# Layer 3: the eight-bit products write integers, ScalarE turns them into bf16, and the row scale is read from PSUM

**Profile.** How to read it: one execution, slowest core, us unless ns; L and a number is a source line. 1 busy time by engine, 2 the same in 40 slices (tenths; PEclk the granted TensorE clock), 3 DMA queues, 4 the chain that set the end, 5 groups by cost and what they waited for, 6 DMA issues and landing times. The chain is left out here.

```text
span 1449.0 us, 19630 instructions
## 1 busy us (share of the span) xinstructions
PE 1237.2 (85%) x6170; PEld 957.7 (66%) x6170; DVE 1044.9 (72%) x2037; ACT 586.0 (40%) x1048; POOL 387.4 (27%) x314
## 2 busy tenths in 40 slices
PE   1889999999999999774478899999929899999985
PEld 1567676776767677653257788888927777777763
DVE  6768686869696967252958865555455899999886
ACT  2133343444434344432544455555624333344331
POOL 3130404041313231202234233333131231333211
PEclk9989999999999999877569999999968999999997
DMA  4322121212121102000121111110042222212100
GB/s 137 108 59 73 44 74 58 73 58 73 58 73 58 61 28 74 15 1 25 59 88 59 58 59 59 58 58 30 1 117 62 66 76 73 72 34 64 33 16 29
DMA packets 55590, 84.06 MB, mean 58 GB/s; under 512 B 13004, under 2 KB 45788, under 8 KB 51188
## 3 DMA queue, kind: packets, MB, share of 16 engines
q1 hardware_dynamic: 48608, 75.12, 16.8%
q10 hardware_dynamic: 6932, 8.30, 1.7%
HBM read 74.75 MB, written 8.65 MB: 58 GB/s over the span
## 5 line engine op out<-in xcount | busy, mean ns | idle before, releaser
L1444 DVE TENSOR_TENSOR hid_lo<-hid,hid_hi 128x512 fp32r<-128x512 f32 x128 | 93.5, 735 | 100.2 <-ACT hid_hi L1346 99.9
L1916 PE MATMUL bank<-hc_part,taps 128*128 128x512 f32 x576 | 153.5, 415 | 1.5 <-ACT s L1651 1.3
L1285 PE MATMUL bank<-w2hi,hid_hi 128*128 128x256 f32 x512 | 130.2, 287 | 4.3 <-ACT hid_hi L1346 4.3
L1345 ACT ACTIVATE hid<-bank 128x512 f32<-128x512 f32 x128 | 76.5, 597 | 139.5 <-PE bank L1268 139.5
L1916 PEld LDWEIGHTS bank<-hc_part,taps 128*128 128x128 f32 x576 | 110.9, 197 | 29.5 <-issue 3.2
L1285 PE MATMUL bank<-w2lo,hid_hi 128*128 128x256 f32 x512 | 128.7, 284 | 0.0
L745 PE MATMUL bank<-hg_part,wproj 128*128 128x512 f32 x384 | 117.0, 441 | 8.3 <-DVE hg_part L586 4.9
L413 ACT ACTIVATE hid<-bank 128x512 f32<-128x512 f32 x64 | 38.2, 596 | 197.0 <-PE bank L745 193.9
L1285 PEld LDWEIGHTS bank<-w2hi,hid_hi 128*128 128x128 f32 x512 | 98.1, 192 | 15.4 <-ACT hid_hi L1346 7.6
L745 PE MATMUL bank<-du_part,wfc 128*128 128x512 f32 x384 | 107.7, 423 | 0.2 <-DVE mean_r L602 0.2
L745 PE MATMUL bank<-xa_part,w 128*128 128x512 f32 x384 | 101.0, 402 | 4.5 <-DVE xa_part L721 4.2
(11 more groups left out here) (254 smaller groups left out, 2797.4 us busy)
## 6 DMA issues: line engine op xcount, KB each, us to landing
w1raw<-in_L_ffn_w SPq DMA_DIRECT2D x8, 1024.0 KB, 5.3
w2raw<-in_L_ffn_w SPq DMA_DIRECT2D x8, 1024.0 KB, 4.8
w1e<-in_L_ffn_w SPq DMA_DIRECT2D x8, 1024.0 KB, 4.8
w2e<-in_L_ffn_w SPq DMA_DIRECT2D x8, 1024.0 KB, 4.8
places_b<-places SPq DMA_DIRECT2D x32, 256.0 KB, 4.4
xc<-in_xp SPq DMA_DIRECT2D x32, 129.0 KB, 2.2
xu<-in_xp SPq DMA_DIRECT2D x32, 128.0 KB, 2.3
xd<-in_xp SPq DMA_DIRECT2D x32, 128.0 KB, 2.2
```

What stands on the lines that cost most here:

```text
L1285: nc.tensor.matmul(sums_of(place, i), hid_hi[:, g % 2, i * P:(i + 1) * P], wpart[:, c, :], start=c == 0 and i % 2 == 0 and wpart is w2hi, ...
L1345: nc.scalar.activation(hid[:, g % 2, :], bank[g % 2][:], ACT.Gelu_apprx_tanh)
L1444: nc.vector.tensor_tensor(hid_lo[:, g % 2, :], hid[:, g % 2, :], hid_hi[:, g % 2, :].bitcast(F32), ALU.subtract).then_inc(lo_ready, 1)
L1916: return nc.tensor.matmul(out, lhsT, rhs, start=start, stop=stop)
```

**Old kernel.**

| what | value |
|---|---|
| median of three runs | 1454.3 us |
| profiled execution: its own time | 1451.06 us |
| profiled execution: its span | 1449.0 us |
| TensorE (PE) busy over the span | 1237.2 us, 85% |
| VectorE (DVE) busy | 1044.9 us, 72% |
| ScalarE (ACT) busy | 586.0 us, 40% |
| GpSimd (POOL) busy | 387.4 us, 27% |
| mean granted TensorE clock | 0.927 |

**Computes.**

```python
# layer 3, conditioning: low-rank adapter, residual, layer norm
h = relu(hidden @ w1 + b1); x = hidden + (h @ w2 + b2)
normed = (x - mean(x)) * rsqrt(var(x) + 1e-05) * gamma + beta
# layer 3, feed-forward
def act_quant(x):
    scale = 127.0 / jnp.clip(jnp.max(jnp.abs(x), axis=-1, keepdims=True), 1e-05)
    return jnp.clip(jnp.round(x * scale), -128, 127) / scale
h = bit_linear(normed, w1)          # act_quant of the input, ternary weights, 256 -> 1024
h = depthwise_conv1d(h, conv_w, conv_b)   # three taps along the tokens
h = jax.nn.silu(h)
out = bit_linear(h, w2)             # act_quant of the hidden row, ternary weights, 1024 -> 256
# layer 2, router: t = x A^T (rank), scores = x' @ gate_w with x' = t B^T + emb
```

**Patch.** In the tail of layer 3 all eight products run on VectorE, read the scale straight from `bank[5]` and write int32 over `s`; ScalarE copies each integer chunk to bf16 `q2`. The copy of the scale to `rb2` is gone. The second product now waits for all eight products first, as it overwrites `bank[5]`. The eight-bit input is handled likewise: one VectorE instruction per tile writes integers, and ScalarE scales them back. In layer 2's router (run in the rounds of layers 0 and 1), eight small products against an identity and the gate become four against one joint matrix.

```diff
 # GpSimd
-            def times_scale(o, c):
-                pool.wait_ge(rb2_ready, o + 1)
-                nc.gpsimd.tensor_tensor(s[:, c, :], s[:, c, :], rb2[:], ALU.mult).then_inc(pr2_ready, 1)
 # ScalarE
+            def eight_bit_hidden(b, c):
+                act.wait_ge(sr_ready, HC * b + c + 1)
+                nc.scalar.copy(q2[:, c, :], s[:, c, :].bitcast(I32)).then_inc(q2_ready, 1)
+
+            def dequantized_input(f):
+                for i in range(TILES):
+                    act.wait_ge(xi_ready, TILES * f + i + 1)
+                    nc.scalar.activation(u[:, i, :], u[:, i, :].bitcast(I32), ACT.Copy, scale=small[:, 6, i:i + 1]).then_inc(xq_ready, 1)
...
-                    act.wait_ge(rb2_done, o + 1)
-                    nc.scalar.copy(rb2[:], bank[5][:]).then_inc(rb2_ready, 1)
+                    eight_bit_hidden(o, 0)
                     gate(b, 0)
+                    eight_bit_hidden(o, 1)
                     upper_results(f + 1, 1)
                     gate(b, 1)
                     upper_hidden(b, 3)
+                    eight_bit_hidden(o, 2)
...
                     gate(b, 2)
                     upper_hidden(b, 4)
+                    eight_bit_hidden(o, 3)
+                    eight_bit_hidden(o, 4)
                     gate(b, 3)
                     upper_hidden(b, 5)
+                    for c in range(5, HC):
+                        eight_bit_hidden(o, c)
...
+                    dequantized_input(f)
 # VectorE
             def eight_bit_input(f):
                 for i in range(TILES):
-                    step(nc.vector.tensor_scalar(u[:, i, :], u[:, i, :], small[:, 5, i:i + 1], ROUND, ALU.mult, ALU.add))
-                settle(f)
-                for i in range(TILES):
-                    nc.vector.tensor_scalar(u[:, i, :], u[:, i, :], ROUND, small[:, 6, i:i + 1], ALU.subtract, ALU.mult).then_inc(xq_ready, 1)
+                    nc.vector.tensor_scalar(u[:, i, :].bitcast(I32), u[:, i, :], small[:, 5, i:i + 1], None, ALU.mult).then_inc(xi_ready, 1)
...
-            def eight_bit_hidden(b, quarter):
-                dve.wait_ge(rb2_ready, b + 1)
-                first = 2 * quarter
-                for c in range(first, first + 3):
-                    if c < first + 2 and c < HALF:
-                        nc.vector.tensor_tensor(s[:, c, :], s[:, c, :], rb2[:], ALU.mult).then_inc(sr_ready, 1)
-                    if c > first:
-                        if c <= HALF:
-                            dve.wait_ge(sr_ready, HALF * b + c)
-                        else:
-                            dve.wait_ge(pr2_ready, HALF * b + c - HALF)
-                        nc.vector.tensor_scalar(q2[:, c - 1, :], s[:, c - 1, :], ROUND, ROUND, ALU.add, ALU.subtract).then_inc(q2_ready, 1)
+            def times_scale(b, c):
+                dve.wait_ge(rb2_done, b + 1)
+                nc.vector.tensor_tensor(s[:, c, :].bitcast(I32), s[:, c, :], bank[5][:], ALU.mult).then_inc(sr_ready, 1)
...
-                tail(eight_bit_hidden, 0)
+                tail(times_scale, 0)
+                tail(times_scale, 1)
                 back(lower_hidden, 2)
-                tail(eight_bit_hidden, 1)
+                tail(times_scale, 2)
+                tail(times_scale, 3)
                 back(lower_hidden, 3)
-                tail(eight_bit_hidden, 2)
-                tail(eight_bit_hidden, 3)
+                tail(times_scale, 4)
+                tail(times_scale, 5)
+                tail(times_scale, 6)
                 back(lower_hidden, 4)
+                tail(times_scale, 7)
                 front(norm_statistics)
 # TensorE
             def second_product(b):
-                pe.wait_ge(rb2_ready, b + 1)
+                pe.wait_ge(sr_ready, HC * b + HC)
 # layers 0 and 1, TensorE
                     for i in range(TILES):
-                        m = mm(bank[2][:, i * R:(i + 1) * R], tt[:, i * P:(i + 1) * P], ident[0:R, 0:R], True, True)
-                    for i in range(TILES):
-                        m = mm(bank[2][:, TILES * R + i * E:TILES * R + (i + 1) * E], tt[:, i * P:(i + 1) * P], bgate[:], True, True)
+                        m = mm(bank[2][:, i * (R + E):(i + 1) * (R + E)], tt[:, i * P:(i + 1) * P], turn_tt[:], True, True)
```

More of the change, by code:

```diff
@@ L115, in layers_0_and_1 @@
         gate2 = sb("gate2", [P, KD, E])
-        bgate = sb("bgate", [R, E])
+        turn_tt = sb("turn_tt", [R, R + E])
         idx = sb("idx", [1, B], I32)
@@ L599, in setup @@
                 dve.wait_ge(bgate_done, 1)
-                nc.vector.tensor_copy(bgate[:], bank[2][0:R, 0:E]).then_inc(setup_v, 1)
+                nc.vector.tensor_copy(turn_tt[:, 0:R], ident[0:R, 0:R])
+                nc.vector.tensor_copy(turn_tt[:, R:R + E], bank[2][0:R, 0:E]).then_inc(setup_v, 1)
                 dve.wait_ge(setup_p, 1)
@@ L629, in body @@
                     dve.wait_ge(sc_done, l + 1)
-                    nc.vector.tensor_copy(keep["t_all"][:, bass.ds(l, 1), :].rearrange("p o n -> p (o n)"),
-                                          bank[2][:, 0:TILES * R]).then_inc(ttt_ready, 1)
-                    scp = bank[2][:, TILES * R:TILES * (R + E)].rearrange("p (i e) -> p i e", i=TILES)
+                    turned = bank[2][:, 0:TILES * (R + E)].rearrange("p (i n) -> p i n", i=TILES)
+                    nc.vector.tensor_copy(keep["t_all"][:, bass.ds(l, 1), :].rearrange("p o (i r) -> p (o i) r", i=TILES),
+                                          turned[:, :, 0:R]).then_inc(ttt_ready, 1)
+                    scp = turned[:, :, R:R + E]
                     nc.vector.reduce_max(small[:, 5, :], scp, AX_X).then_inc(sstep, 1)
@@ L1532, in layer_3 @@
         diag2_ready = sem("diag2_ready")
+        xi_ready = sem("xi_ready")
         xq_ready = sem("xq_ready")
@@ L1537, in layer_3 @@
         rb2_done = sem("rb2_done")
-        rb2_ready = sem("rb2_ready")
         hc_done = sem("hc_done")
@@ L1546, in layer_3 @@
         sr_ready = sem("sr_ready")
-        pr2_ready = sem("pr2_ready")
         q2_ready = sem("q2_ready")
@@ L1620, in body @@
                     lower_results(f + 1, 1)
-                if o is not None:
-                    for c in range(HC // 2, HC):
-                        times_scale(o, c)
                 if f is not None:
@@ L1675, in body @@
                         nc.scalar.copy(x3t[:, k, :], bank[6 + k][:]).then_inc(x3t_ready, 1)
+                if o is not None:
+                    eight_bit_hidden(o, 0)
                 if b is not None:
                     gate(b, 0)
+                if o is not None:
+                    eight_bit_hidden(o, 1)
                 if ahead:
@@ L1750, in residual_of_2 @@
                                         x2[:, q * HT * D:(q + 1) * HT * D], ALU.add).then_inc(x3_ready, 1)
-            LN = 26
+            LN = 22
             m = [0]
```

**Predicted.** TensorE's 3.2 us pause was taken to cap each round's gain. Six full rounds 7 us, two rounds without a tail 1, last two 6, joint turning 2: 16 us, perhaps 1 more from the clock; 1437 us predicted, 1426 to 1448.

**Outcome.** The kernel now needs 1.5% less time.

| | before | after |
|---|---|---|
| median of the timed runs | 1454.0 us (4 runs, 1449.15 to 1454.54) | 1430.33 us (4 runs, 1428.88 to 1436.13) |
| ratio after to before | | 0.9852, 95% interval 0.9817 to 0.9887 |
| span of the profiled execution | 1449.0 us | 1427.5 us |
| first turn of layer 3's eight-bit input starts at | 1087.42 us | 1080.15 us |
| from there to the end (layer 3's stretch) | 361.6 us | 347.4 us |

The kernel is 1.5% faster, 23.7 us by the medians. Of the 21.5 us between the two spans, 14.2 lie in layer 3's stretch and 7.3 ahead of it, where only the joint turning of layers 0 and 1 is different. The 7.3 us are those of one pair of traces: in the traces of this case, the three kernels with the joint turning reached this turn at 1080.15, 1083.08 and 1085.91 us, and the four with layers 0 and 1 as before at 1086.02 to 1088.42 us.

A forecast was written before the change was run, and what follows sets the result against it.

The forecast's parts named there:

- VectorE's 5 us in a round: Layer 3's tail: VectorE work falls from 10.5 to 5.5 us, but little of these 5 us lies on the path.
- The gain of a full round, 1.2 us: Layer 3's full rounds: norm starts 0.7 us earlier, chain to the turn 0.5 us shorter; 7 us over six rounds.
- second half: Chain from the norm to the turn of the eight-bit input in layer 3: shorter by 0.5 us.
- the second pass of 1.14 us: VectorE's second pass over layer 3's eight-bit input, claimed to drop out of the chain from norm to turn.
- ScalarE's last scaling: End of layer 3's chain to the turn: replaces VectorE's second pass, estimated at 0.4 to 0.6 us.
- all six full rounds win this: Layer 3: each of the six full rounds gains the same 1.2 us, 7 us in all.
- the 3.2 us pause of one round: TensorE's wait for VectorE's eight-bit input before turning it in layer 3; at most about 3.2 us a round can be won.
- The last two rounds, 3 us each: Layer 3's end, where nothing hides the tail: less VectorE work and a ScalarE copy win 3 us in each round.
- The joint turning, 2 us: Layers 0 and 1: dropping four tiny products in each of eight rounds wins an estimated 2 us in all.
- The clock, 1 us: 1 us more won if a shorter pause leaves TensorE at the higher clock more often.

**Why the prediction was right or wrong.**

The main cause of the outcome is TensorE's path, shortened at two places. In layer 3, TensorE waits for the eight-bit input before it turns it, and this comes earlier: a full round went from 42.33 to 41.19 us at full clock, and the time from the last such turn to the end, the last two rounds, from 64.1 to 59.3 us; with layer 3's part alone the kernel took 1437.7 us. In layers 0 and 1, 64 TensorE instructions on 8 columns went away; with the joint turning alone the kernel took 1446.5 us against 1454.0, and with those instructions doubled in the kernel before, 1461.2 us against 1454.8. The forecast was 1437 us, between 1426 and 1448; measured were 1430.3 us. The time fell in the range, but one term was far too small, one step was drawn wrongly, and layer 3's total came near the forecast by errors that cancelled, which is luck.

**That VectorE's 5 us in a round are mostly off the path: right.** With only the tail changed (its products on VectorE from PSUM, ScalarE's copies behind them), VectorE had 4.9 us less to do in a full round and the round took 0.67 us less. With two more products put into the kernel after where VectorE waited, 1.2 us of VectorE in a round, the round stayed at 41.20 us. What sets the norm's start is the adapter's output from TensorE: VectorE began 1.0 us after it before and 0.13 us after it now.

**The gain of a full round, 1.2 us: right in its sum (1.14), wrong in its second half.** The norm was to start 0.7 us earlier and the chain from norm to turn to lose 0.5 us. Counted from one turn to the next at full clock (the norm's start in the trace less the turn ahead of it):

| kernel | adapter ends | norm starts | next turn | norm to turn |
|---|---|---|---|---|
| before | 26.50 | 27.46 | 42.33 | 14.87 |
| only the tail changed | 26.32 | 26.45 | 41.66 | 15.21 |
| only the input changed | 26.16 | 27.14 | 41.79 | 14.65 |
| after | 26.08 | 26.21 | 41.19 | 14.98 |

The norm starts 1.25 us earlier, and the chain behind it is 0.11 us longer, not 0.5 shorter. Two things ate the second pass of 1.14 us. ScalarE's last scaling was taken as 0.4 to 0.6 us, an estimate with no row behind it; but all four scalings are ScalarE's, it takes 0.43 us for each (1.71 us for four, against VectorE's 1.13), and it ends 0.95 us after VectorE, so the input's change alone shortens the chain by 0.2 us. And an earlier norm meets the upper part of a hidden chunk that ScalarE hasn't yet written: VectorE waits 0.24 us for it in the middle of the chain, where before there was no wait, and the chain with only the tail changed is 0.34 us longer. What made up for it was not foreseen either: TensorE reaches the end of the adapter 0.3 us sooner with only the input changed. VectorE's search for the largest hidden values stands behind the input's last pass and starts one pass earlier, and a pause of 0.23 us that TensorE had ahead of its turn of these values is gone. That the one comes from the other fits the order of work and is not shown; the other 0.1 us is not placed.

**That all six full rounds win this: wrong for the last.** The forecast took the 3.2 us pause of one round for all six. In the sixth the pause was 0.56 us, and the round went from 40.88 to 40.63 us at the same mean clock, 0.25 us less and not 1.2.

**The last two rounds, 3 us each: too much.** From the last turn to the end of the last SiLU it is 39.49 us before and 37.56 after, 1.9 us less; from there to the end 24.6 and 21.8 us, 2.8 less. Together that is 4.7 us where 6 were forecast; the same layer 3 behind the old layers 0 and 1 took 60.3 us for these rounds in place of 59.3, so about 1 us of it differs between two traces of one code. It is the tail's doing: with only the tail changed the two took 60.4 us, with only the input changed 63.7. The timeline of the end after:

```profile
1413.18 4.87 DVE L1855 TENSOR_TENSOR s<-s,bank 128x512 int32<-128x512 f32 x8 [2.03 <-PE bank L1919]
1413.90 4.80 ACT L1647 CAST q<-s 128x512 bf16<-128x512 int32 x8 [8.19 <-DVE s L1855]
...
1418.11 5.10 PE L1919 MATMUL bank<-wq,q 128*128 128x256 bf16 x32 [4.96 <-ACT q L1647]
```

VectorE and ScalarE run as a pair, one chunk behind each other. The integer form takes 5.5 us from the first product to the end of the last copy, where products and roundings took 9.5 (from 1432.4 to 1441.9). But the whole second product now stands behind the last product of VectorE, as it overwrites the bank with the scale; before, its first quarter ran beside the products and roundings.

**The joint turning, 2 us: wrong, the term that was mis-sized.** With the joint turning alone the kernel took 7.5 us less (4 to 10 by the interval). The step counted "four tiny products" in each of eight rounds and gave each 0.06 us. In the trace a product of two fp32 operands is two instructions, so there were eight in a round; and each takes 0.13 us though it has 8 columns. The row was there to be read. The timeline of one round in the kernel before:

```profile
233.72 1.11 PE L745 MATMUL bank<-ident,tt 68*128 68x68 f32 x8
234.67 1.01 PE L745 MATMUL bank<-bgate,tt 68*128 68x8 f32 x8
236.73 0.37 PE L745 MATMUL bank<-gt,sel 24*128 24x512 bf16 x1 [1.06 <-DVE sc L636]
```

and in the kernel after:

```profile
231.49 1.11 PE L747 MATMUL bank<-turn_tt,tt 68*128 68x76 f32 x8
233.66 0.37 PE L747 MATMUL bank<-gt,sel 24*128 24x512 bf16 x1 [1.05 <-DVE sc L638]
```

Eight instructions of 8 columns take 1.01 us and eight of 68 columns 1.11: nearly all of it is the instruction, not its columns. Each has a load of stationary weights of its own, and eight of these loads take 0.97 us in either case; that they set the pace is likely and not shown. Adding 8 columns to the 68 costs nothing (1.11 again). The wait of TensorE for VectorE's scores behind them is the same, 1.06 and 1.05 us, so all that goes ahead of it is won: from the first of these products to the next one of TensorE 3.01 us before and 2.17 after, 0.84 us a round and 6.7 in eight. The Trainium skill ("TensorE: Matmul & The Clock Gate", section "Back-to-back issue gap") says that between 1 and 64 columns a product costs the same, about 60 cycles, and that in a stream the load of the weights counts too. The trace agrees that the columns don't matter there; its 0.13 us are five times those cycles.

**The clock, 1 us: more.** Of the second to the fifth full round of layer 3, two had a stretch at half clock before (a granted clock of 0.50) and took 1.2 us more each, and none has one after: 2.4 us in this pair of traces. A causal link to the shorter pause is argued and not shown.

Together: in layer 3 (from the first turn of the eight-bit input to the end) 14 us were forecast, 15 with the clock, and 14.2 measured. That is 8.5 us in the six full rounds, 2.4 of them the clock's, where 7 and 1 were forecast; 1.0 in the round behind the first turn; and 4.7 in the last two rounds, where 6 were forecast. Ahead of layer 3 it was 2 and 7.5.

**What to carry to other kernels.**

Where two engines are both near 90% busy in a round, find the one wait of the bottleneck and the engine that ends it, and count what the change moves between the last thing TensorE delivers there and the end of that wait; 4.8 of the 5.9 us taken off VectorE in a round brought nothing here. Read the wait in every round before multiplying it: TensorE's was 3.2 to 3.3 us in five of the full rounds and 0.56 us in the sixth. Price small products by instructions, each with its load of weights, from a row of the same form, and not by columns: 64 of them cost about 7 us. And when the end of a chain passes to another engine, take that engine's time for all the pieces, not for the last one: the slower of the two sets when the chain ends.

**What the runs showed of the hardware.**

- In the kernel before, a VectorE product of 128x512 with both operands in SBUF took 1.265 us on average, between 0.68 and 1.78: in the last round one took 1.75 us while GpSimd worked on its own half of the chunks, and the next, begun after GpSimd's last product had ended at 1438.7, took 0.68 us. The rounding passes to bf16 beside them took 0.41 to 1.50 us. A product with an operand in PSUM took 0.677 us, also beside GpSimd: in the kernel after two of them took 0.64 us each (1219.36 to 1220.63) while GpSimd's subtraction ran (1217.17 to 1220.59). The Trainium skill ("SBUF — State Buffer", section "Who interferes with whom") has it that a VectorE instruction with at most one SBUF input, outside the two-port modes, does not contend with GpSimd, and one with two SBUF inputs contends with a GpSimd instruction that reads SBUF. The traces agree.
- Writing int32 cost VectorE nothing here: the input's pass took 0.346 us a tile as int32 and 0.347 as fp32. ScalarE took 0.622 us to turn 128x512 int32 in SBUF into bf16, against 0.587 us for its fp32 copies of that size from PSUM.
- Stretches of TensorE at half clock (1.2 GHz) in the second to the fifth full round of layer 3, by the pause ahead of the turn in the kernel's full-clock rounds: 3.2 us, in 6 of 12 rounds (three kernels with the old layer 3); 2.95 us, in 2 of 4; 2.67 us, in 2 of 4; 2.44 us, in 1 of 12 (three kernels with the new one). A round with one took 1.2 to 1.5 us more. These are one trace for each kernel, so this is a pattern and no proof.
